# Zeroing a scratch table of expert rows: 19 stores in a setup block against 16 stores spread over an attention stage's context loop

## The chip, the cores and the metric

The kernel is one program on one core of a Trainium2 chip. The metric is device time in microseconds (us) of one execution; a kernel's time is the median over its runs. A core has TensorE (PE in the profile; its weight loads are PEld), VectorE (DVE), ScalarE (ACT), GpSimd (POOL) and SyncE (SP, which issues transfers). An engine's own queue is shown with a q behind the name (ACTq, SPq): transfers, waits and branches stand there. Transfers run on 16 DMA engines beside the compute engines; they are issued by SP and ACT, and the indirect ones by POOL.

## The reference, cut to what matters

The model is four layers of cross-attention to a context and a mixture of experts, on `x` of 32 x 64 tokens with 256 features (2048 tokens, in 16 tiles of 128). Each layer adds `tanh(g_xattn[l])` times its attention and `tanh(g_ffn[l])` times its experts' output:

```python
# layer 0, attention: 16 heads of 16; keys and values from ctx_1024 (32, 64, 128)
q = _ln(split(x_ln @ Wq + bq), qn_w, qn_b);  k = _ln(split(ctx @ Wk + bk), kn_w, kn_b)
x = x + tanh(g_xattn[0]) * (attn(q, k, v) @ Wo + bo)
# layer 0, experts: 8 experts, the best 2 per token
top_v, top_i = top_k(x_ln @ w_gate, 2);  w = softmax(top_v)
x = x + tanh(g_ffn[0]) * sum_j w[j] * expert[top_i[j]](x_ln)
```

Layers 1 to 3 are of the same form with other widths.

## The kernel before, in words

The program is a row of blocks. All five engines meet at a barrier at a block's end, and none starts the next block before the last of them is there. The first block loads `x`, layer 0's weights and bias vectors, and makes constants on POOL. The second is the setup of layer 0's attention, in `run_l0x`; the third is that attention itself (`narrow_attention`); then come the experts (`moe_part`, key `l0f`), and so on through layer 3.

The expert stage sorts tokens by expert: POOL writes each token's row to two places of a table in device memory, `expert_rows`, of 19456 rows of 256 numbers (19.9 MB), SP loads the table tile by tile, and results go back into it. Places that no token gets must hold zeros, so the whole table is zeroed once. `fill_rows` does it by copying a zeroed strip of `attn_w` (columns from 8192) into the table; each copy adds 16 to the semaphore `zero_fill`, and POOL's scatter and SP's next loads in `moe_part` wait for all of them.

Before the change this copy sits in the second block: POOL zeroes the strip, signals `route_consts`, and ACT issues 19 copies of 1 MB. POOL goes on with constants of the routing (`earlier`, `tile_starts`, `tile_ids`) and masks of the attention.

The third block works tile by tile in software-pipelined order. SP runs `load_contexts`: it loads the context of tile 0, then for each tile i waits until TensorE has transposed the context of tile i (`x_turned`; there is one buffer, `c_tok`) and loads that of tile i + 1. In tile 0 it also issues the weights of the next stage (`load_next`: the router, four pieces `wi`, one `wo`, 3 MB). Tiles 1 to 14 are a hardware loop, and tile 15 is written out. DVE normalizes `x`, POOL makes its inverse deviation (lines 202 and 205), PE transposes `xn` (line 214) and `c_tok` (line 217), ACT copies both to `xcT` (line 1726), and the projections, scores and softmax follow.

Of the kernel before, what the change touches and what calls it, by code (L numbers as in the profile page):

```python
# [12 lines left out]
F32 = mybir.dt.float32  # L13
U32 = mybir.dt.uint32
I32 = mybir.dt.int32
U8 = mybir.dt.uint8
ALU = mybir.AluOpType
# [3 lines left out]
P = 128  # L21
# [51 lines left out]
def flamingo_kernel(nc, io, out, parts):  # L73
    ctx = ExitStack()
    with ctx:
# [172 lines left out]
                     io["L0_xattn_" + name].rearrange("(a b d) -> a b d", a=1, b=1).broadcast_to([1, P // hd, hd]))  # L248


        with nc.Block() as block:
            @block.sync
            def _(sp):
                sp.dma_start(gates_raw[:, 0:4], io["g_xattn"].rearrange("(a g) -> a g", a=1).broadcast_to([P, 4]))\
                    .then_inc(weights_in["first"], 16)
                sp.dma_start(gates_raw[:, 4:8], io["g_ffn"].rearrange("(a g) -> a g", a=1).broadcast_to([P, 4]))\
                    .then_inc(weights_in["first"], 16)

                sp.dma_start(x[:, 0:GROUP, :], x_rows[:, 0:GROUP, :]).then_inc(x_first_in, 16)
                if parts[0] == "l0x":  # L260
                    load_l0x_products(sp)
                sp.dma_start(x[:, GROUP:TILES, :], x_rows[:, GROUP:TILES, :]).then_inc(x_rest_in, 16)
                if parts[0] != "l0x":
                    sp.wait_ge(x_first_in, 16)
                    sp.wait_ge(x_rest_in, 16)

            @block.gpsimd
            def _(pool):
                pool.memset(ident[:, :], 0.0).then_inc(setup, 1)
                pool.memset(ones[:, :], 1.0).then_inc(setup, 1)  # L270
                pool.memset(c_even[:, :, :], 0.0).then_inc(setup, 1)
                pool.memset(c_odd[:, :, :], 0.0).then_inc(setup, 1)
                pool.memset(minus_half[:, :], -0.5).then_inc(setup, 1)
                pool.memset(ln_eps[:, :], LN_EPS).then_inc(setup, 1)
                pool.memset(rms_eps[:, :], P * LN_EPS).then_inc(setup, 1)
                pool.memset(head_eps[:, :], 16 * 1e-6).then_inc(setup, 1)
                pool.iota(iota8[:, :], [[1, EXPERTS]], base=0, channel_multiplier=0,
                          allow_small_or_imprecise_dtypes=True).then_inc(setup, 1)
                pool.wait_ge(setup, 9)
                pool.affine_select(out=ident[:, :], in_=ident[:, :], compare_op=ALU.not_equal, fill=1.0, base=0,  # L280
                                   pattern=[[-1, P]], channel_multiplier=1).then_inc(setup, 1)

            @block.scalar
            def _(act):
                if parts[0] == "l0x":
                    load_l0x_vectors(act)
                act.wait_ge(weights_in["first"], 32)
                act.activation(tanh_g[:, :], gates_raw[:, :], ACT.Tanh).then_inc(gates_tanh, 1)

            @block.vector  # L290
            def _(dve):
                dve.wait_ge(gates_tanh, 1)
                dve.tensor_scalar(half_g[:, :], tanh_g[:, 4:8], 0.5, None, ALU.mult).then_inc(gates_scaled, 1)
                dve.tensor_scalar(quarter_g[:, :], tanh_g[:, 4:8], 0.25, None, ALU.mult).then_inc(gates_scaled, 1)
# [78 lines left out]
            dve.wait_ge(sem(s["maxima"]), at(s["maxima"], g, GROUP))  # L373
            dve.tensor_copy(tops_f[:, :, :], tops_i[:, :, 0:2]).then_inc(sem(s["maxima"]), 1)

        SLOT_CAP = BATCH * SEQ
        SLOT_TILES = 2 * BATCH * SEQ // P + EXPERTS - 1
        FILL = 2048
        FILL_ROWS = P * FILL // DIM
        SLOT_ROWS = -(-((EXPERTS - 1) * SLOT_CAP + SLOT_TILES * P) // FILL_ROWS) * FILL_ROWS  # L380
        expert_rows = nc.dram_tensor("expert_rows", (SLOT_ROWS, DIM), F32).ap()
        fills = SLOT_ROWS // FILL_ROWS
        zero_fill = ctx.enter_context(nc.semaphore("zero_fill"))
        route_consts = ctx.enter_context(nc.semaphore("route_consts"))
        earlier = sb("earlier", [P, P])
        slots = sb("slots", [P, TILES, 2], U32)
        shares = sb("shares", [P, 2, TILES])

        def fill_rows(queue):

            rows = expert_rows.rearrange("(p n) d -> p (n d)", p=P)
            for c in range(fills):
                queue.dma_start(rows[:, c * FILL:(c + 1) * FILL], attn_w[:, 8192:8192 + FILL]).then_inc(zero_fill, 16)

        def chunks_of(hid):

            n = -(-hid // P)
# [2 lines left out]
        def moe_part(layer, key, hid, nw):  # L400
# [62 lines left out]
            with nc.Block() as block:  # L463
                @block.sync
                def _(sp):
                    sp.wait_ge(zero_fill, 16 * fills)
                    load_next(sp, key)
                    sp.wait_ge(sem(sc_s), since(sc_s, 32 * TILES))
                    sp.wait_ge(sem(table_s), since(table_s, 9))
                    rows = {}  # L470

                    def load_tile(j):
                        rows[j] = sp.value_load(row_i[0:1, j:j + 1], min_val=0, max_val=SLOT_ROWS - P)
                        sp.dma_start(x_in[:, j % 4, :], expert_rows[bass.ds(rows[j], P), :]).then_inc(sem(x_loaded[j % 4]), 16)

                    def store_tile(j):
                        sp.wait_ge(sem(y_s), since(y_s, j + 1))
                        sp.dma_start(expert_rows[bass.ds(rows.pop(j), P), :], y_out[:, j % 4, :]).then_inc(sem(y_stored[j % 4]), 16)

                    for j in range(4):  # L480
                        load_tile(j)
                    for j in range(NT):
                        if j + 4 < NT:
                            sp.wait_ge(sem(in_turned), since(in_turned, j + 1))
                            load_tile(j + 4)
                        if j >= 2:
                            store_tile(j - 2)
                    store_tile(NT - 2)
                    store_tile(NT - 1)
# [140 lines left out]
                def _(pool):  # L630
# [28 lines left out]
                                out=expert_rows, out_offset=bass.IndirectOffsetOnAxis(ap=slots[:, i, n:n + 1], axis=0),  # L659
                                in_=xn_r[:, i, :], in_offset=None).then_inc(sem(sc_s), 16)  # L660

                    pool.wait_ge(zero_fill, 16 * fills)
                    for i in range(-3, TILES + 1):
                        if i + 3 < TILES:
                            inverse_spread(i + 3)
# [139 lines left out]
                            add_expert(i - 1, 1, both_in)  # L805
            block_ends()

        tile_starts = sb("tile_starts", [P, EXPERTS, TILES])
        tile_ids = sb("tile_ids", [P, SLOT_TILES])

        router = sb("router", [P, 4, KC, EXPERTS])

# [44 lines left out]
        def load_contexts(sp, key, s, rows_used=None):  # L857

            def tile(i):
                if not is_last(i):  # L860
                    load_context(sp, i + 1, s, s["turned"])
                if rows_used is not None:
                    load_context_rows(sp, i, s, rows_used)
                if first(i):
                    load_next(sp, key)
            load_context(sp, 0, s, s["turned"])
            over_tiles(sp, tile)

# [1133 lines left out]
        def run_l0x():  # L2002
# [4 lines left out]
            with nc.Block() as block:  # L2007
                @block.gpsimd
                def _(pool):
                    step = in_turn(pool, made)  # L2010
                    make_masks(pool, step, hd)
                    step(pool.memset(attn_w[:, 8192:8192 + FILL], 0.0))
                    pool.sem_inc(route_consts, 1)
                    step(pool.memset(o_all[:, 1536:2304], 0.0))
                    step(pool.memset(earlier[:, :], 1.0))
                    step(pool.affine_select(out=earlier[:, :], in_=earlier[:, :], compare_op=ALU.is_ge, fill=0.0, base=-1,
                                            pattern=[[1, P]], channel_multiplier=-1))
                    step(pool.iota(tile_starts[:, :, :], [[SLOT_CAP, EXPERTS], [P, TILES]], base=0, channel_multiplier=0,
                                   allow_small_or_imprecise_dtypes=True))
                    step(pool.iota(tile_ids[:, :], [[1, SLOT_TILES]], base=0, channel_multiplier=0,  # L2020
                                   allow_small_or_imprecise_dtypes=True))
                    step(pool.memset(key_side[:, :, :], 1.0))

                    step(pool.affine_select(out=key_side[:, :, :], in_=key_side[:, :, :], compare_op=ALU.is_ge, fill=0.0,
                                            base=main - 1, pattern=[[0, 2], [-1, SEQ]], channel_multiplier=SEQ))
                    step(pool.affine_select(out=key_side[:, :, :], in_=key_side[:, :, :], compare_op=ALU.is_ge, fill=0.0,
                                            base=SEQ - main, pattern=[[0, 2], [1, SEQ]], channel_multiplier=-SEQ))

                @block.scalar
                def _(act):  # L2030
                    act.wait_ge(route_consts, 1)
                    fill_rows(act)

                @block.tensor
                def _(pe):
# [370 lines left out]
```

## Time and the profile before

| What | us |
|---|---|
| median of 3 runs (2317.28 to 2322.22) | 2320.58 |
| the profiled execution's own time | 2319.88 |
| its span, first to last instruction | 2318.1 |
| lies around the span | 1.78 |
| mean granted TensorE clock | 0.856 |

The profiled execution lies 0.70 us under the median. The page also gives the busy time of each engine, in all and in 40 slices of the span (some 58 us each); the trace gives each instruction's start and duration and what released it.

### The profile page before, as it was taken

To read this page: it belongs to the slowest core of one execution; us is meant where nothing else is said; L and a number is where in the kernel's file an instruction comes from. 1 tells how busy PE (TensorE), PEld (TensorE's weight loads), DVE (VectorE), ACT (ScalarE), POOL (GpSimd) and SP (SyncE) were. 2 spreads that over 40 slices of the span, in tenths; PEclk is the share of its full clock that TensorE was granted. 3 is DMA by queue.
4 is the path that set the end of the run, shared out by engine and by line. 5 is a ranking of instruction groups with operands and counts; after the bars stand their busy time and mean duration, and the time that the engine had idled before them with its cause. 6 is when DMAs were issued, how large, how long until landed. Compare 5 with 4: busy or idle time off the path is not lost. (4 is left out here: it accounts for less than half of the span.)

```text
span 2318.1 us, 36405 instructions
## 1 busy us (share of the span) xinstructions
PE 1774.2 (77%) x11236; PEld 1281.2 (55%) x11236; DVE 1307.3 (56%) x3027; ACT 655.8 (28%) x1428; POOL 712.0 (31%) x986
## 2 busy tenths in 40 slices
PE   1688875845899999998497177777579459999986
PEld 0355544633566666665375144444446259999975
DVE  0688873434666666665333488888433345555554
ACT  0243330422333433332032133334023112222211
POOL 1565637132333333333701433333620320000000
PEclk9788875877999999998599588889579779999997
DMA  9300013433000000001132410000422210000001
GB/s 344 122 5 3 5 51 114 129 117 102 6 7 7 6 7 5 7 6 28 65 102 94 124 46 3 3 3 2 139 81 89 84 35 9 10 10 8 9 5 37
DMA packets 102715, 117.48 MB, mean 51 GB/s; under 512 B 19680, under 2 KB 92778, under 8 KB 99434
## 3 DMA queue, kind: packets, MB, share of 16 engines
q1 hardware_dynamic: 88182, 70.99, 9.8%
q0 software_dynamic: 9216, 25.18, 3.2%
q10 hardware_dynamic: 5236, 20.32, 2.3%
q8 instruction: 39, 0.64, 0.1%
q14 instruction: 42, 0.34, 0.1%
HBM read 66.51 MB, written 49.94 MB: 50 GB/s over the span
## 5 line engine op out<-in xcount | busy, mean ns | idle before, releaser
L677 POOL DMA_INDIRECT E<-expert_rows,slots x96 | 90.9, 947 | 343.4 <-DMA expert_rows<-o_all 315.1
L1641 PE MATMUL bank_s<-qk_all,o_all 128*64 128x512 f32 x384 | 141.4, 872 | 64.8 <-DVE E L1891 42.7
L549 PE MATMUL bank_p<-ffn_w,E 128*128 x468 | 171.5, 490 | 0.0
L1581 POOL TENSOR_TENSOR qk_all<-o_all,head_mask 128x512 f32<-128x512 f32 (+1 forms) x64 | 111.1, 1756 | 159.1 <-ACT o_all L1745 126.7
L202 POOL TENSOR_TENSOR var<-mv,ln_eps 128x1 f32<-128x1 f32 x64 | 17.5, 273 | 411.7 <-DVE mv L184 411.7
L1155 POOL TENSOR_TENSOR rnorm<-ssq_e,minus_half 128x4 f32<-128x4 f32 x128 | 128.9, 1007 | 10.1
L767 DVE COPY PT<-bank_s 128x128 f32<-128x128 f32 (+2 forms) x117 | 44.3, 379 | 154.9 <-PE bank_s L559 154.9
L1153 POOL TENSOR_TENSOR ssq_e<-ssq,rms_eps 128x4 f32<-128x4 f32 x128 | 26.9, 210 | 332.2 <-DVE ssq L1167 332.2
L1167 DVE TENSOR_REDUCE ssq<-stage 128x4 f32<-128x512 f32 x128 | 87.8, 686 | 70.2 <-ACT stage L1097 64.1
L982 PE MATMUL bank_p<-attn_w,xcT 128*128 128x512 f32 x256 | 124.6, 610 | 0.6 <-ACT xcT L1090 0.6
L1295 PE MATMUL bank_p<-xcT,attn_w 128*128 128x128 f32 x1024 | 123.6, 280 | 1.2 <-ACT xcT L1371 1.2
L1295 PEld LDWEIGHTS bank_p<-xcT,attn_w 128*128 128x128 f32 x1024 | 120.1, 195 | 3.6 <-ACT xcT L1371 1.8
L1174 DVE TENSOR_TENSOR qn<-bank_p,rnorm 128x512 f32<-128x512 f32 x128 | 88.1, 689 | 60.1 <-POOL rnorm L1155 57.9
L1032 PE MATMUL bank_y<-attn_w,o_all 128*128 128x256 f32 x512 | 118.4, 380 | 0.8 <-DVE o_all L1203 0.8
L1032 PEld LDWEIGHTS bank_y<-attn_w,o_all 128*128 128x128 f32 x512 | 97.2, 190 | 33.6 <-issue 21.5
L1346 PE MATMUL bank_y<-attn_w,o_all 128*128 128x256 f32 x512 | 113.1, 379 | 0.0
L1097 ACT ACTIVATE stage<-bank_p 128x512 f32<-128x512 f32 x128 | 76.3, 596 | 115.5 <-PE bank_p L982 104.4
L993 PE MATMUL bank_t<-ident,qn 128*128 128x128 f32 x512 | 83.0, 285 | 32.8 <-DVE qn L1174 31.8
L1759 ACT ACTIVATE E<-E 128x512 f32<-128x512 f32 x96 | 60.5, 630 | 167.9 <-DVE E L1891 167.9
L1346 PEld LDWEIGHTS bank_y<-attn_w,o_all 128*128 128x128 f32 x512 | 97.3, 190 | 13.2
L658 POOL DMA_INDIRECT expert_rows<-qk_all,slots x96 | 96.0, 1000 | 27.4 <-issue 27.0
L1641 PEld LDWEIGHTS bank_s<-qk_all,o_all 128*64 128x64 f32 x384 | 30.4, 178 | 132.6 <-DVE E L1891 63.0
(314 smaller groups left out, 4071.2 us busy)
## 6 DMA issues: line engine op xcount, KB each, us to landing
expert_rows<-attn_w ACTq DMA_DIRECT2D x19, 1024.0 KB, 16.8
E<-expert_rows SPq DMA_DIRECT2D x117, 128.0 KB, 2.0
expert_rows<-o_all SPq DMA_DIRECT2D x117, 128.0 KB, 1.7
c_tok<-in_ctx_dram SPq DMA_DIRECT2D x64, 64.0 KB, 1.8
attn_w<-in_L_xattn_Wq_dram SPq DMA_DIRECT2D x2, 2048.0 KB, 7.7
attn_w<-in_L_xattn_Wo_dram SPq DMA_DIRECT2D x2, 2048.0 KB, 16.4
ffn_w<-in_L_ffn_wi_dram SPq DMA_DIRECT2D x4, 512.0 KB, 14.7
c_even<-in_ctx_dram SPq DMA_DIRECT2D x32, 64.0 KB, 2.3
```

The lines of the kernel that those rows point to most:

```text
L549: mm = pe.matmul(bank_p[j % 2][:, 0:2 * hid], x_inT[:, j % 2, k, :], ffn_w[:, bass.ds(experts[j] * (2 * hid) + k * EXPERTS * 2 * hid, 2 * ...
L658: pool.indirect_dma_start(out=expert_rows, out_offset=bass.IndirectOffsetOnAxis(ap=slots[:, i, n:n + 1], axis=0), in_=xn_r[:, i, :], in_of ...
L677: pool.indirect_dma_start(out=y_pair[:, i % 4, n, :], out_offset=None, in_=expert_rows, in_offset=bass.IndirectOffsetOnAxis(ap=slots[:, i, ...
L982: mm = pe.matmul(bank_p[0][:, :], xcT[:, k, :], wq[:, k, cols], start=(k == 0), stop=(k == KC - 1))
L1032: mm = pe.matmul(bank_y[:, 0:DIM], OT[:, h, :], w2[:, h, :], start=(h == 0), stop=(h == 15))
L1155: pool.tensor_tensor(rnorm[:, c], ssq_e[:, c], minus_half[:, 0:4], ALU.pow).then_inc(sem(rn), 1)
L1167: dve.tensor_reduce(ssq[:, 4 * j:4 * j + 4], stage[:, j % 2, :].rearrange("p (h d) -> p h d", h=4), AX, ALU.add).then_inc(sem(sqs), 1)
L1174: dve.tensor_tensor(qn[:, j % 2, :].rearrange("p (h d) -> p h d", h=4), bank_p[j % 2][:, :].rearrange("p (h d) -> p h d", h=4), rnorm[:, 4 ...
L1295: mm = pe.matmul(bank_p[j % 2][:, h * P:(h + 1) * P], m[:, k, 4 * j + h, :], xcT[:, k, :], start=(k == 0), stop=(k == KC - 1))
L1346: mm = pe.matmul(bank_y[:, 0:DIM], OT[:, 8 * g + h, :], w2[:, 8 * g + h, :], start=(g == 0 and h == 0), stop=(g == 1 and h == 7))
L1581: eng.tensor_tensor(kb[:, f, b, :, :], qkT_n[:, 2 + f, b * SEQ:(b + 1) * SEQ].unsqueeze(1).broadcast_to([P, in_half, SEQ]), head_mask[:, 0 ...
L1641: mm = pe.matmul(bank_s[g % 2][rows, :], qkT_n[:, f, rows], kb[:, f, b, h0:h0 + 8, :], start=True, stop=True)
```

## The change

`expert_rows` and what goes with it are now declared ahead of the first block. The three routing constants and the zeroed strip are made by POOL at the end of the first block. ACT's part of the second block is gone, and so are POOL's five instructions there. The table is zeroed in 16 pieces of 2432 numbers per partition in place of 19 of 2048 (the table has 19456 rows either way), each issued by SP at the end of one turn of `load_contexts` of the first attention stage; in the hardware loop the address comes from the loop's counter. The waits on `zero_fill` are for 16 copies now.

```diff
+        SLOT_ROWS = -(-((EXPERTS - 1) * SLOT_CAP + SLOT_TILES * P) // (P * 8)) * P * 8
+        FILL = SLOT_ROWS * DIM // P // TILES
...
+        def fill_rows(queue, i):
+
+            rows = expert_rows.rearrange("(p n) d -> p (n d)", p=P)
+            queue.dma_start(rows[:, bass.ds(i * FILL, FILL)], attn_w[:, 8192:8192 + FILL]).then_inc(zero_fill, 16)
+
         with nc.Block() as block:
...
+                pool.memset(earlier[:, :], 1.0).then_inc(setup, 1)
+                pool.iota(tile_starts[:, :, :], [[SLOT_CAP, EXPERTS], [P, TILES]], base=0, channel_multiplier=0,
+                          allow_small_or_imprecise_dtypes=True).then_inc(setup, 1)
+                pool.iota(tile_ids[:, :], [[1, SLOT_TILES]], base=0, channel_multiplier=0,
+                          allow_small_or_imprecise_dtypes=True).then_inc(setup, 1)
+                pool.memset(attn_w[:, 8192:8192 + FILL], 0.0).then_inc(setup, 1)
+                pool.wait_ge(setup, 14)
+                pool.affine_select(out=earlier[:, :], in_=earlier[:, :], compare_op=ALU.is_ge, fill=0.0, base=-1,
+                                   pattern=[[1, P]], channel_multiplier=-1).then_inc(setup, 1)
...
-        FILL = 2048
-        FILL_ROWS = P * FILL // DIM
...
-        def fill_rows(queue):
-
-            rows = expert_rows.rearrange("(p n) d -> p (n d)", p=P)
-            for c in range(fills):
-                queue.dma_start(rows[:, c * FILL:(c + 1) * FILL], attn_w[:, 8192:8192 + FILL]).then_inc(zero_fill, 16)
...
-                    sp.wait_ge(zero_fill, 16 * fills)
+                    sp.wait_ge(zero_fill, 16 * TILES)
...
-                    pool.wait_ge(zero_fill, 16 * fills)
+                    pool.wait_ge(zero_fill, 16 * TILES)
...
                 if first(i):
                     load_next(sp, key)
+                if key == "l0x":
+                    fill_rows(sp, i)
...
-                    step(pool.memset(attn_w[:, 8192:8192 + FILL], 0.0))
-                    pool.sem_inc(route_consts, 1)
                     step(pool.memset(o_all[:, 1536:2304], 0.0))
-                    step(pool.memset(earlier[:, :], 1.0))
-                    step(pool.affine_select(out=earlier[:, :], in_=earlier[:, :], compare_op=ALU.is_ge, fill=0.0, base=-1,
-                                            pattern=[[1, P]], channel_multiplier=-1))
-                    step(pool.iota(tile_starts[:, :, :], [[SLOT_CAP, EXPERTS], [P, TILES]], base=0, channel_multiplier=0,
-                                   allow_small_or_imprecise_dtypes=True))
-                    step(pool.iota(tile_ids[:, :], [[1, SLOT_TILES]], base=0, channel_multiplier=0,
-                                   allow_small_or_imprecise_dtypes=True))
                     step(pool.memset(key_side[:, :, :], 1.0))
...
-                @block.scalar
-                def _(act):
-                    act.wait_ge(route_consts, 1)
-                    fill_rows(act)
```

On ACT, the end of the first block, the second block and the start of the attention stage stand as follows before the change (the first branch ends the first block, the row that waits on a `..._release` semaphore enters a block).

```order
L288 ACTIVATE tanh_g<-gates_raw 128x8 [waits w_first]
L251 UNCONDITIONAL_BRANCH
L2029 UNCONDITIONAL_BRANCH [waits barrier_Pool_Activation_PE_DVE_SP_release]
L393 DMA expert_rows<-attn_w 128x2048 [waits route_consts]
L393 DMA expert_rows<-attn_w 128x2048 x18
L2007 UNCONDITIONAL_BRANCH
L1720 UNCONDITIONAL_BRANCH [waits barrier_Pool_Activation_PE_DVE_SP_release]
L1726 ACTIVATE xcT<-bank_t 128x384 [waits x_turned]
```

In the changed kernel the same place of ACT has these rows.

```order
L315 ACTIVATE tanh_g<-gates_raw 128x8 [waits w_first]
L269 UNCONDITIONAL_BRANCH
L1728 UNCONDITIONAL_BRANCH [waits barrier_Pool_Activation_PE_DVE_SP_release]
L1734 ACTIVATE xcT<-bank_t 128x384 [waits x_turned]
```

The 19 copies are gone from ACT, which has nothing left to do in the second block.

On SP, the end of tile 0's turn and the hardware loop over tiles 1 to 14 of the attention stage's contexts (up to the block's end) stand like this before the change.

```order
L848 DMA c_tok<-in_ctx_dram 128x128 [waits x_turned]
L142 DMA router<-in_L_ffn_w_gate_dram 128x2x8
L142 DMA ffn_w<-in_L_ffn_wi_dram 128x8x128 x4
L142 DMA ffn_w<-in_L_ffn_wo_dram 128x8x256
L54 UNCONDITIONAL_BRANCH
L54 ISA
L848 ISA [waits x_turned]
L848 DMA c_tok<-in_ctx_dram 128x128
L54 REGISTER_ALU
L54 COMPARE_AND_BRANCH
L1587 UNCONDITIONAL_BRANCH
```

The same place of SP in the changed kernel, from `wi` on:

```order
L142 DMA ffn_w<-in_L_ffn_wi_dram 128x8x128 x4
L142 DMA ffn_w<-in_L_ffn_wo_dram 128x8x256
L267 DMA expert_rows<-attn_w 128x2432
L54 UNCONDITIONAL_BRANCH
L54 ISA
L854 ISA [waits x_turned]
L854 DMA c_tok<-in_ctx_dram 128x128
L267 ISA
L267 DMA expert_rows<-attn_w 128x2432
L54 REGISTER_ALU
L54 COMPARE_AND_BRANCH
L267 DMA expert_rows<-attn_w 128x2432
```

One copy into the table now follows the weights in tile 0, one follows each context in the loop, and the last one, of tile 15, follows the loop with no wait ahead of it.

On POOL, the second block reads like this before the change, from the second mask on.

```order
L1989 AFFINE_SELECT head_mask<-head_mask 128x8 [waits l0_masks]
L2012 MEMSET attn_w 128x2048 [waits l0_masks]
L2014 MEMSET o_all 128x768 [waits l0_masks]
L2015 MEMSET earlier 128x128 [waits l0_masks]
L2016 AFFINE_SELECT earlier<-earlier 128x128 [waits l0_masks]
L2018 IOTA tile_starts 128x128 [waits l0_masks]
L2020 IOTA tile_ids 128x39 [waits l0_masks]
L2022 MEMSET key_side 2x128 [waits l0_masks]
L2024 AFFINE_SELECT key_side<-key_side 2x128 [waits l0_masks]
L2026 AFFINE_SELECT key_side<-key_side 2x128 [waits l0_masks]
```

In the changed kernel POOL's first block ends with five more instructions, and the second has five fewer.

```order
L298 AFFINE_SELECT ident<-ident 128x128 [waits setup]
L300 MEMSET earlier 128x128
L301 IOTA tile_starts 128x128
L303 IOTA tile_ids 128x39
L305 MEMSET attn_w 128x2432
L307 AFFINE_SELECT earlier<-earlier 128x128 [waits setup]
L269 UNCONDITIONAL_BRANCH
L2016 UNCONDITIONAL_BRANCH [waits barrier_Pool_Activation_PE_DVE_SP_gather]
L1993 MEMSET head_mask 128x8
L1994 MEMSET o_all 128x512 [waits l0_masks]
L1995 AFFINE_SELECT head_mask<-head_mask 128x8 [waits l0_masks]
L1997 AFFINE_SELECT head_mask<-head_mask 128x8 [waits l0_masks]
```

The strip that the copies read is thus ready before the first block's barrier.

## Rows read from the trace of the kernel before

**Rows 1.** The page's slices: share of the DMA engines' time, in tenths.

```profile
DMA  9300013433000000001132410000422210000001
```

**Rows 2.** Waits from 0 to 330 us: engine, tile, line, releaser; total, times, longest.

```profile
DVE st L182 <- PEq L2007: 26.1, 1, 26.1
...
PE bank_t L217 <- DMA c_tok<-in_ctx_dram: 4.4, 1, 4.4
```

**Rows 3.** Timeline, 0 to 80 us: start, duration, engine, line, operation, count [idle before].

```profile
13.99 0.21 ACT L288 ACTIVATE tanh_g<-gates_raw 128x8 f32<-128x8 f32 x1
...
16.02 1.80 POOL L2012 MEMSET attn_w<- 128x2048 f32 x1
...
17.89 0.15 DVE L2047 TENSOR_SCALAR norm_cols<-norm_cols 128x3 f32<-128x3 f32 x1
17.90 25.73 ACTq L393 DMA_DIRECT2D expert_rows<-attn_w  x19
17.98 0.74 POOL L2014 MEMSET o_all<- 128x768 f32 x1 [0.15 <-POOL attn_w L2012]
...
19.99 0.19 POOL L2022 MEMSET key_side<- 2x128 f32 x1
...
20.61 0.28 POOL L2026 TENSOR_SCALAR_AFFINE_SELECT key_side<-key_side 2x128 f32<-2x128 f32 x1
```

**Rows 4.** Line 2007, the second block's barrier: duration ns min/median/max, start us.

```profile
L2007 DVEq DRAIN  x1: 1002/1002/1002, 17.1 to 17.1; - x1
...
L2007 ACTq DRAIN  x1: 158/158/158, 43.7 to 43.7; - x1
```

**Rows 5.** Timeline, 43 to 52 us: the attention stage's start, columns as in Rows 3.

```profile
44.10 0.43 DVE L182 BATCH_NORM_STATS2 st<-x 128x6 f32<-128x256 f32 x1 [26.06 <-PEq L2007]
...
46.27 0.69 PE L214 MATMUL bank_t<-ident,xn 128*128 128x128 f32 x2 [29.44 <-DVE xn L191]
...
51.34 0.48 PE L217 MATMUL bank_t<-ident,c_tok 128*128 128x128 f32 x1 [4.37 <-DMA c_tok<-in_ctx_dram]
```

**Rows 6.** Line 393, the 19 copies: issue ns min/median/max; then issue to landing.

```profile
L393 ACTq DMA_DIRECT2D expert_rows<-attn_w x19: 362/1276/3187, 17.9 to 41.4; - x19
...
DMA to landing us min/median/max: 3.9/16.8/27.1
```

**Rows 7.** Windows, 18 to 80 us: busy of PE, PEld, DVE, ACT, POOL; clock, DMA share, GB/s.

```profile
18.00:44.00 26.00, 0.00 (x0) 0.00 (x0) 0.04 (x1) 0.00 (x0) 2.42 (x8) 1.00 0.99 407
44.00:60.00 16.00, 8.78 (x18) 4.95 (x19) 2.15 (x6) 1.06 (x5) 0.75 (x2) 1.00 1.02 417
60.00:80.00 20.00, 10.15 (x25) 5.80 (x24) 4.52 (x11) 2.95 (x9) 9.20 (x8) 0.66 0.96 300
```

**Rows 8.** Timeline of SP alone, 40 to 330 us, columns as in Rows 3.

```profile
52.23 1.26 SPq L142 DMA_DIRECT2D router<-in_L_ffn_w_gate_dram  x1
...
69.82 1.68 SPq L142 DMA_DIRECT2D ffn_w<-in_L_ffn_wo_dram  x1
```

**Rows 9.** Tile `c_tok`, 44 to 345 us: ns min/median/max, first and last start; landing.

```profile
L848 SPq DMA_DIRECT2D c_tok<-in_ctx_dram x16: 332/333/1691, 44.1 to 284.3; - x16
...
L217 PE MATMUL bank_t<-ident,c_tok x16: 272/273/476, 51.3 to 299.8; 128*128 128x128 f32 x16
...
DMA to landing us min/median/max: 1.7/1.8/7.5
```

**Rows 10.** Timeline, 78 to 112 us: third context's transpose, and projection matmuls.

```profile
89.01 0.27 PE L217 MATMUL bank_t<-ident,c_tok 128*128 128x128 f32 x1
...
90.06 1.03 PE L1605 MATMUL bank_p<-attn_w,xcT 128*128 128x256 f32 x4
```

**Rows 11.** The first projection, from the timeline of 0 to 80 us.

```profile
52.39 2.07 PE L1605 MATMUL bank_p<-attn_w,xcT 128*128 128x256 f32 x4 [0.58 <-ACT xcT L1726]
```

**Rows 12.** Lines 1849 (DVE) and 1814 (POOL), whole stage: ns min/median/max, first and last start.

```profile
L1849 DVE TENSOR_TENSOR qn<-bank_p,mean_n x16: 691/692/692, 59.7 to 307.5; 128x512 f32<-128x512 f32 x16
...
L1814 POOL TENSOR_TENSOR rnorm<-ssq_e,minus_half x16: 5437/5438/5773, 65.8 to 310.0; 128x32 f32<-128x32 f32 x16
```

**Rows 13.** Timeline, 310 to 345 us: the expert stage's first instruction on POOL.

```profile
339.02 0.14 POOL L631 IOTA o_all<- 128x8 f32 x1 [16.06 <-POOLq L1587]
```

More of the change, by code:

```diff
@@ L248, in load_l0x_vectors @@
                      io["L0_xattn_" + name].rearrange("(a b d) -> a b d", a=1, b=1).broadcast_to([1, P // hd, hd]))
+        SLOT_CAP = BATCH * SEQ
+        SLOT_TILES = 2 * BATCH * SEQ // P + EXPERTS - 1
+        SLOT_ROWS = -(-((EXPERTS - 1) * SLOT_CAP + SLOT_TILES * P) // (P * 8)) * P * 8
+        FILL = SLOT_ROWS * DIM // P // TILES
+        expert_rows = nc.dram_tensor("expert_rows", (SLOT_ROWS, DIM), F32).ap()
+        zero_fill = ctx.enter_context(nc.semaphore("zero_fill"))
+        earlier = sb("earlier", [P, P])
+        slots = sb("slots", [P, TILES, 2], U32)
+        shares = sb("shares", [P, 2, TILES])
+        tile_starts = sb("tile_starts", [P, EXPERTS, TILES])
+        tile_ids = sb("tile_ids", [P, SLOT_TILES])
+        def fill_rows(queue, i):
+            rows = expert_rows.rearrange("(p n) d -> p (n d)", p=P)
+            queue.dma_start(rows[:, bass.ds(i * FILL, FILL)], attn_w[:, 8192:8192 + FILL]).then_inc(zero_fill, 16)
         with nc.Block() as block:
@@ L374, in two_best @@
             dve.tensor_copy(tops_f[:, :, :], tops_i[:, :, 0:2]).then_inc(sem(s["maxima"]), 1)
-        SLOT_CAP = BATCH * SEQ
-        SLOT_TILES = 2 * BATCH * SEQ // P + EXPERTS - 1
-        FILL = 2048
-        FILL_ROWS = P * FILL // DIM
[L380 to L387, printed above, removed]
-        def fill_rows(queue):
-            rows = expert_rows.rearrange("(p n) d -> p (n d)", p=P)
-            for c in range(fills):
-                queue.dma_start(rows[:, c * FILL:(c + 1) * FILL], attn_w[:, 8192:8192 + FILL]).then_inc(zero_fill, 16)
         def chunks_of(hid):
@@ L806, in moe_part @@
             block_ends()
-        tile_starts = sb("tile_starts", [P, EXPERTS, TILES])
-        tile_ids = sb("tile_ids", [P, SLOT_TILES])
         router = sb("router", [P, 4, KC, EXPERTS])
```

## The prediction

> **What bounds the kernel now.** I read the page's slices first. The DMA engines are 90% busy or more in the first slice of some 58 us and 30% in the second, and then almost idle for three slices [rows 1]. So the zeroing, the one large transfer at the start, is crammed into the first eighty microseconds or so.
>
> Next the waits up to 330 us. The longest single wait on DVE is 26.1 us, once, for the barrier that ends the second block. Further down PE waits 4.4 us, once, for a context to arrive [rows 2]. The timeline says what was late at that barrier. The other engines are through with the second block at about 18 to 21 us, and ACT issues its 19 copies from 17.90 for 25.73 us, until 43.63 [rows 3]. Its drain at 43.7 is the last one in [rows 4], and DVE starts the attention stage at 44.10 [rows 5]. During those 26 us PE and ACT compute nothing, DVE and POOL only finish their setup, and the DMA engines run at 407 GB/s [rows 7]. The reader is to see that it is not the copying that holds the barrier but ACT's issuing of it: one copy takes 0.36 us to issue at best, and 1.28 us in the median, with landing times up to 27.1 us [rows 6]. Issue keeps pace with a full queue. The transfers themselves go on until about 78 us, behind the attention's first tile.
>
> The second loss follows from the same queue. SP issues the first context at the block's start, but it is transposed only at 51.34, after 4.37 us of waiting [rows 5]. From there on the stage's first tiles are a chain of PE, DVE, ACT and POOL, and no later context is waited for [rows 2].
>
> **Parts of the change and their cost.** *The barrier.* With ACT empty in the second block, DVE and POOL set its end. DVE's last instruction ends at 18.04, and its drain, 1.00 us from 17.1, at 18.1 [rows 3, 4]. POOL loses the strip (1.80) and four constants; what stays behind the strip's old start of 16.02 is 0.74 for `o_all` and the `key_side` instructions, the last three in the block, which took from 19.99 to 20.89 [rows 3]. That makes 16.02 + 0.74 + 0.9 and some gaps, about 17.7, and with its drain some 18.0. DVE at 18.1 is the last. From ACT's drain (43.7 + 0.16 = 43.84) to DVE's first instruction at 44.10 it took 0.26 us [rows 4, 5], so DVE starts at about 18.4 in place of 44.10: **25.7 us** earlier.
>
> *The first context.* With the table's copies gone from the start, the context has idle DMA engines. Undisturbed ones land 1.8 us after issue [rows 9], so this one at some 20.2. PE's transposes of `xn` began 2.17 us after DVE and took 0.69 [rows 5], and end at 21.2 now; the context is there about 1 us before. The wait of 4.37 us goes: together **30.1 us**. I keep 25.7 as the lower bound, for a context that is as late as before.
>
> *POOL in the first block.* The strip takes 1.80 x 2432/2048 = 2.14, and the four constants took from 18.72 (the end of `o_all`) to 19.99, 1.3 us [rows 3]: some 3.4 us more. It is hidden behind ACT, whose table load and tanh end at 14.20 [rows 3] and set the first block's end. Without that cover it would cost 3.4.
>
> *Contexts and weights in tile 0.* SP now issues the first fill behind the 3 MB of weights and ahead of the third context. That is the place where the moved copies could hurt. Tile 0's transpose is over at 21.7, so the second context, which stands ahead of the weights, is as early as before relative to the stage. Issuing the six transfers of the weights took from 52.23 to 71.50, 19.3 us, while the queues were full [rows 8]; with nothing ahead of them it should be less, at 0.33 a transfer at best [rows 9] 2 us. I take 2 to 19.3 us. Then comes the fill's issue, 0.36 to 3.19 [rows 6]. The third context is issued between 34.2 (when the second has been transposed) and 44.9 us. At the worst landing seen in this stage, 7.5 us [rows 9], and 1.245 MB (2432 x 128 x 4 bytes) of fill ahead at 417 GB/s [rows 7], 3.0 us, it is there by 55.4. PE wanted it at 89.01 [rows 10], which is 58.9 after the shift. Hidden at the upper bound, with 3.5 us to spare, and with some 20 to spare at the lower.
>
> *Contexts in the loop.* The third context is transposed at 89.01 and the last at 299.8 [rows 9, 10]: 13 tiles in 210.8 us, 16.2 us a tile. A tile's fill is issued right behind its context and needs 3.0 us at 417 GB/s, or 3.9 to 5 with its fixed part by the fastest landing of 1 MB [rows 6]. The next context comes 16 us later. It would have to wait only if a fill took over 16 us, and PE would feel it only past about 30. Cost 0.
>
> The Trainium skill speaks against this move: "DMA: Bandwidth & Descriptors", section "Queues, rings and completion order", says that SP and ACT each own one row of rings, that descriptors of one row are consumed in ring order, and that the DMA engines take turns between rows. By that, the fills were kept apart from the contexts before and now stand in one line with them. The trace shows little of that advantage: in its own row a context still took up to 7.5 us beside ACT's copies [rows 9]. By the rule the sum loses 3 us a tile only if a context is wanted as soon as it is issued, which no tile here does.
>
> *Engines beside the fills.* The fills keep the DMA engines busy for 16 x 3.0 = 48 us of the attention stage, as they did before from 44 to about 78. If DMA slowed the engines, the same instruction would be longer at 60 us than later. Line 1849 on DVE is 691 to 692 ns in all 16 tiles, and line 1814 on POOL 5437 to 5773, its first at 65.8 among them [rows 12]. I take 0; the upper bound is what rounding allows, under 1 us.
>
> *The end of the table.* Fill 15 follows fill 14 with no wait, behind the last context, which SP issued at 284.3 [rows 9] and now would at 254. The experts start at 339.02 [rows 13], now 309. With 5 us for each of two fills there are 45 us to spare, so `zero_fill` delays neither SP nor POOL.
>
> **The sum.** 2319.88 of the profiled execution (span 2318.1 and 1.78 around it) minus 25.7 and 4.4 is **2289.8**. The median was 0.7 above that execution, so I say 2290.
>
> **The rivals.**
>
> *Only the barrier is won* (25.7 us, 2294). The first context is again late, say because `x`'s last 1.5 MB is still landing. For it: only about 1 us of margin. Against: that load was issued before 8 us. Chance 0.07.
>
> *TensorE's clock.* In the first tiles the matmuls are slow: line 1605 takes 2.07 for four at 52.39 and 1.03 at 90.06 [rows 10, 11], twice the pace, which is what 1.2 and 2.4 GHz would do. The granted clock reads 1.00 from 44 to 60 and 0.66 from 60 to 80 [rows 7], so the first figure does not describe those matmuls. PE stood idle for 29.44 us ahead of this stage [rows 5] and will stand idle for some 4. If full clock came from its start, its 18.9 us of work between 44 and 80 [rows 7] would halve: up to 9.5 us more, as far as it lies on the chain, so 2281 to 2290. Against: PE has done almost nothing before either way. Chance 0.05.
>
> *The fills slow the tiles*, the side on which the change loses. Place: the 48 us of the stage with busy DMA engines. To lose, the 16 tiles must give back 30 us, 1.9 each, and as a fill lasts 3.0, the engines would have to run over 60% longer while it streams; or one fill would have to take over 30 us, which is 41 GB/s. By rows 12 neither. At half that price it is 2305. Chance 0.05 for 2300 to 2315, 0.03 for past 2325.
>
> *Nothing is won*: the block's end is held by something else, or the 30 us come back as a wait for `zero_fill` at 309. The first has no row for it (18.1 is the next latest); the second needs 45 us of delay in the fills. Chance 0.03.
>
> **How the numbers follow.** My forecast, 2285 to 2294 around 2290, has 0.77. The range that leaves out under 2 in 10 takes in the context's rival and some cost of the fills, and part of the clock's: 2283 to 2300. A measurement of this kernel can tell about 0.2%, 4.6 us, from no change. Faster by more than that (below 2316) are all cases but the last two: 0.94; within it 0.03; slower 0.03.
>
> **What the profile after would show.** ACT issues no transfer in the second block, and DVE's statistics start near 18.4. The transpose of the first context follows that of `xn` with no wait, near 21.2. SP's third context is issued by 45 and not waited for. Each fill lands within 5 us or so, 16 small humps of DMA activity 16 us apart. Line 1849 is still 692 ns, and POOL enters the experts near 309. It would make me wrong if PE or ACT waited for a context in the loop, if a tile took longer than 16.2 us, or if SP still issued weights when the third context was due.

## The result and the profile after

The changed kernel takes 2287.38 us in the median of 4 runs (2285.62 to 2297.3), the kernel before 2320.65 beside it. The ratio is 0.9867 with a 95% interval of 0.9837 to 0.9898: 33.3 us less by the medians, where 30 were forecast. The ratio stands for 30.9 us (0.0133 of 2320.65), and so nearly do the means of the runs, 2289.42 and 2320.20, which are 30.8 apart: the one run of 2297.3 parts them from the medians, so the 3 us above the forecast are not clear of the noise. The profiled execution took 2288.07, 31.8 less than that of before, with a span of 2286.3.

The page's slices of the changed kernel, DMA engines' share in tenths, answer to [rows 1]: the hump of 9 and 3 is now spread over the first five slices (the fills, as the copies of the strip into the table are called, are issued from 28.7 to 252.3 us). From the sixth slice on the digits are those of the experts, which start in it in both kernels.

```profile
DMA  5221132423000000001233400001222200000001
```

Of the waits of the changed kernel from 0 to 310 us (engine, tile, line, releaser; total, times, longest), the one for the second block's barrier answers to 26.1 in [rows 2]. None for a context is left in the list.

```profile
DVE st L182 <- PEq L2015: 0.3, 1, 0.3
```

The timeline of the changed kernel from 0 to 70 us answers to [rows 3], [rows 5] and [rows 11] (start, duration, engine, line, operation, count, idle before).

```profile
2.95 2.11 POOL L305 MEMSET attn_w<- 128x2432 f32 x1
...
13.57 0.21 ACT L315 ACTIVATE tanh_g<-gates_raw 128x8 f32<-128x8 f32 x1
...
17.01 0.28 POOL L2025 TENSOR_SCALAR_AFFINE_SELECT key_side<-key_side 2x128 f32<-2x128 f32 x1
...
17.78 0.16 DVE L2041 TENSOR_SCALAR norm_cols<-norm_cols 128x3 f32<-128x3 f32 x1
18.22 3.49 SPq L854 DMA_DIRECT2D c_tok<-in_ctx_dram  x2
18.26 0.43 DVE L182 BATCH_NORM_STATS2 st<-x 128x6 f32<-128x256 f32 x1 [0.32 <-PEq L2015]
...
20.44 0.69 PE L214 MATMUL bank_t<-ident,xn 128*128 128x128 f32 x2 [3.50 <-DVE xn L191]
...
20.92 0.42 PE L217 MATMUL bank_t<-ident,c_tok 128*128 128x128 f32 x1
...
21.92 2.07 PE L1613 MATMUL bank_p<-attn_w,xcT 128*128 128x256 f32 x4 [0.58 <-ACT xcT L1734]
```

The strip takes 2.11 us in the first block, beside ACT, which is done only at 13.78. The second block's last compute instruction is DVE's, at 17.94, and the attention stage starts at 18.26 in place of 44.10. The transpose of the first context follows that of `xn` at 20.92, where it waited until 51.34 before.

SP's own timeline, 15 to 330 us, answers to [rows 8]; the second and the third block of lines are from the summaries of line 267 (the fills) and of `c_tok` from 10 to 330 us (duration in ns min/median/max, first and last start; landing).

```profile
21.76 0.43 SPq L142 DMA_DIRECT2D router<-in_L_ffn_w_gate_dram  x1
22.23 4.70 SPq L142 DMA_DIRECT2D ffn_w<-in_L_ffn_wi_dram  x4
26.97 1.64 SPq L142 DMA_DIRECT2D ffn_w<-in_L_ffn_wo_dram  x1
28.65 2.01 SPq L267 DMA_DIRECT2D expert_rows<-attn_w  x1
34.50 0.37 SPq L854 DMA_DIRECT2D c_tok<-in_ctx_dram  x1
35.05 0.36 SPq L267 DMA_DIRECT2D expert_rows<-attn_w  x1
```

```profile
L267 SPq DMA_DIRECT2D expert_rows<-attn_w x16: 349/351/2012, 28.7 to 252.3; - x16
...
DMA to landing us min/median/max: 4.3/4.4/9.7
```

```profile
L217 PE MATMUL bank_t<-ident,c_tok x16: 272/273/421, 20.9 to 267.9; 128*128 128x128 f32 x16
...
DMA to landing us min/median/max: 1.7/1.8/4.0
```

With nothing queued ahead, the weights take 6.9 us of issue and not 19.3. The third context is issued at 34.50, the moment the second has been transposed, and no context lands later than 4.0 us after issue. A fill takes 0.35 us to issue and 4.4 to land in the median; the slowest landing, 9.7, is that of the first fill, which stands behind the weights. Line 1849 of before is line 1857 now, still 691 to 692 ns, and POOL enters the experts at 306.55 [rows 12, 13]:

```profile
L1857 DVE TENSOR_TENSOR qn<-bank_p,mean_n x16: 691/692/692, 29.3 to 275.0; 128x512 f32<-128x512 f32 x16
```

```profile
306.55 0.14 POOL L639 IOTA o_all<- 128x8 f32 x1 [15.98 <-POOLq L1595]
```

So the gain is 25.84 us at the stage's start, 30.42 at the first context, 32.47 at the experts' start and 31.8 at the end.

### The profile page after: what moved, and what is told of

Same layout as the page of the kernel before. It is cut to its first block and busy times, and to the rows that moved or that the text cites. A ratio compares the mean times of both kernels' runs of the same rounds, so it can differ in the third digit from the quotient of the medians.

```text
span 2286.3 us, 36429 instructions
## 1 busy us (share of the span) xinstructions
PE 1772.3 (78%) x11236; PEld 1278.9 (56%) x11236; DVE 1306.4 (57%) x3027; ACT 656.5 (29%) x1428; POOL 712.6 (31%) x986
## 5 line engine op out<-in xcount | busy, mean ns | idle before, releaser
L1161 POOL TENSOR_TENSOR ssq_e<-ssq,rms_eps 128x4 f32<-128x4 f32 x128 | 26.9, 210 | 331.9 <-DVE ssq L1175 331.9
```

## The experiments

The order is that of the questions: which half of the change pays, what held ACT, where the fills may stand, whether they cost anything, and what TensorE's clock does.

**Constants alone.** ACT keeps the copies, in the second block, but 16 of them, and the strip is ready.

```diff
-                if key == "l0x":
-                    fill_rows(sp, i)
...
+                @block.scalar
+                def _(act):
+                    for c in range(TILES):
+                        fill_rows(act, c)
```

> Half of the change: constants and zeroed strip made in the first block, but the 16 copies (static addresses) issued by ACT in the second block. If ACT's issue against a full queue holds the barrier, the copies only start when ACT enters the block, 14.4 us in place of 17.9, and everything keeps its wait: 2319.9 - 3.5 = 2316, the attention stage starts near 40.6, and the first context is still waited for, some 4 us. If the constants on POOL were what held the block, 2290.

Measured: 2315.12 us, ratio 0.9971 (0.996 to 0.9981). From the timeline of this kernel, 12 to 60 us:

```profile
14.44 22.41 ACTq L267 DMA_DIRECT2D expert_rows<-attn_w  x16
...
37.32 0.43 DVE L182 BATCH_NORM_STATS2 st<-x 128x6 f32<-128x256 f32 x1 [19.31 <-PEq L2013]
...
44.91 0.48 PE L217 MATMUL bank_t<-ident,c_tok 128*128 128x128 f32 x1 [4.72 <-DMA c_tok<-in_ctx_dram]
```

ACT holds the barrier again, and the first context waits 4.72 us. The stage starts at 37.32, earlier than the 40.6 expected: ACT is through in 22.41 us with 16 copies, against 25.73 with 19 of the same bytes in all. The early start gives 3.5 us and the smaller number of copies the other 3.3.

**Fewer copies.** The same, with 4 copies of 5.0 MB.

```diff
-        FILL = SLOT_ROWS * DIM // P // TILES
+        FILL = SLOT_ROWS * DIM // P // 4
...
-                    for c in range(TILES):
+                    for c in range(4):
                         fill_rows(act, c)
```

> As the kernel with the constants alone moved (16 copies by ACT in the second block, 22.4 us of issue from 14.44, stage start 37.3), but the table is zeroed by 4 copies of 5.0 MB. If ACT's issue is held by a queue that is full by bytes, the same 19.9 MB hold it as long: issue ends near 37 and the time is 2315. If it goes by copies, at the 1.3 us that each took after the first, issue ends near 19.5, the stage starts near 20, the first context still waits some 4 us or more and the third too: about 2300.

Measured: 2307.92 us (2301.4 to 2312.08), ratio 0.9947 (0.9929 to 0.9964). From its timeline, 13 to 60 us:

```profile
14.75 3.29 ACTq L267 DMA_DIRECT2D expert_rows<-attn_w  x4
...
18.51 0.43 DVE L182 BATCH_NORM_STATS2 st<-x 128x6 f32<-128x256 f32 x1 [0.48 <-PEq L2013]
...
34.71 0.48 PE L217 MATMUL bank_t<-ident,c_tok 128*128 128x128 f32 x1 [13.34 <-DMA c_tok<-in_ctx_dram]
```

It is not the bytes that hold the issue: the same 19.9 MB take 3.29 us, and the barrier is free at 18.5, as in the changed kernel. But now the copies stand in front of the first context, which is waited for 13.34 us (and three contexts 17.8 in all), where some 4 or more were expected, so that 12.9 us of the gain are left by the medians, less than half. A barrier without a wait is not enough; the traffic has to be out of the contexts' way too. That ACT's copies have a row of rings of their own did not protect the contexts: the turn-taking between rows of which "DMA: Bandwidth & Descriptors" of the Trainium skill speaks ("Queues, rings and completion order") let 13 us of waiting pass here, behind large copies, and 4 to 5 behind small ones. The summary of `c_tok` in this kernel, 10 to 340 us, has the slowest landing:

```profile
DMA to landing us min/median/max: 1.7/1.7/16.2
```

**Copies alone.** The loop of the changed kernel, with strip and constants in the second block as before.

```diff
...
-                pool.memset(attn_w[:, 8192:8192 + FILL], 0.0).then_inc(setup, 1)
...
+                    step(pool.memset(attn_w[:, 8192:8192 + FILL], 0.0))
                     step(pool.memset(o_all[:, 1536:2304], 0.0))
+                    step(pool.memset(earlier[:, :], 1.0))
...
```

> The other half: the 16 copies in the context loop on SP, but strip and constants made by POOL in the second block as before. POOL's last instruction there then ends at 20.9 as before, so the stage starts at about 21.4 in place of 18.3: 3.1 us later than the changed kernel, 2287.4 + 3.1 = 2290.5. If the place of the early clock rise in the first tiles is a matter of when the stage starts, the shift at the experts' start is not 3.1 but between 1 and 6. If POOL's constants cost nothing: 2287.4.

Measured: 2294.56 us (2291.78 to 2296.28), ratio 0.9888 (0.987 to 0.9907). From the timeline of this kernel, 13 to 60 us:

```profile
20.44 0.28 POOL L2024 TENSOR_SCALAR_AFFINE_SELECT key_side<-key_side 2x128 f32<-2x128 f32 x1
...
21.24 0.43 DVE L182 BATCH_NORM_STATS2 st<-x 128x6 f32<-128x256 f32 x1 [2.67 <-PEq L2006]
```

POOL now ends last and the stage starts 2.98 us later than in the changed kernel, as expected (3.1). The medians lie 7.2 us apart and the profiled executions 3.7 (2291.78 and 2288.07); the stage itself was 3.8 longer here, of which more below. So the constants and the strip are worth some 3 us at the stage's start, here where POOL ends last, and much the same with the constants alone, where the ready strip let ACT start 3.5 us earlier.

**All copies in tile 0.**

```diff
-                if key == "l0x":
-                    fill_rows(sp, i)
+                if key == "l0x" and first(i):
+                    for c in range(TILES):
+                        fill_rows(sp, c)
```

> All 16 copies issued by SP in tile 0, behind the next stage's weights and ahead of the third context; nothing else differs from the changed kernel. If transfers of SP go in line, 3 MB of weights at 300 GB/s (10 us) and 19.9 MB at 417 GB/s (48 us) stand ahead of the third context, issued from 22 on: it lands near 80, and PE wants it at 56.8: a wait of some 23 us, 2310. If a context gets past the copies, 2287.

Measured: 2314.32 us, ratio 0.9974 (0.996 to 0.9989). One line of its waits, 0 to 320 us:

```profile
PE bank_t L217 <- DMA c_tok<-in_ctx_dram: 22.3, 1, 22.3
```

The third context comes 22.3 us late, against 23 worked out from bytes and rates; it lands 0.2 us behind the last copy (50.1 + 31.8 and 49.3 + 32.4, issue and time to landing), so what SP issues goes in line. That agrees with the ring order of "DMA: Bandwidth & Descriptors" of the Trainium skill ("Queues, rings and completion order"). The time is 26.9 us longer than that of the changed kernel by the medians and 23.6 in the profiled executions. Spreading the copies over the loop is what makes them free. This run also shows how long SP takes to issue such copies: the second to the ninth (window 30.2 to 34.0 us), then the next six (34.2 to 49 us).

```profile
L267 SPq DMA_DIRECT2D expert_rows<-attn_w x8: 432/458/489, 30.1 to 33.6; - x8
```

```profile
L267 SPq DMA_DIRECT2D expert_rows<-attn_w x6: 2412/2500/2509, 34.1 to 46.7; - x6
```

**Copies from ACT in the loop.** The line per tile moves from `load_contexts` to the head of ACT's `tile`.

```diff
-                if key == "l0x":
-                    fill_rows(sp, i)
...
                     def tile(i):
+                        if key == "l0x":
+                            fill_rows(act, i)
                         spread_v(i)
```

> The copies in the same loop, one a tile, but issued by ACT at the head of its tile and so in ACT's own queue, not in the line of the contexts. If a fill is done long before the next context, the queue does not matter: 2287 plus at most 16 x 0.35 us of issue on ACT where it lies on the chain, so 2285 to 2293. If the line on SP costs the contexts something, this is faster than the changed kernel by up to 3 us a tile.

Measured: 2288.39 us, ratio 0.9861 (0.9842 to 0.9879), the same as the changed kernel. The summary of `c_tok` in this kernel gives the landing of the contexts:

```profile
DMA to landing us min/median/max: 1.7/1.7/1.9
```

The latest context lands after 1.9 us and not 4.0, and it is worth nothing, since PE wants it 16 us after issue.

**Twice the traffic.** Each tile copies a second piece into a table that nothing reads, and the experts wait for 32 copies.

```diff
...
                 if key == "l0x":
                     fill_rows(sp, i)
+                    fill_rows(sp, i, spare_rows)
```

> Every piece is copied twice, the second time into another table of the same size that nothing reads; the experts wait for 32 copies. The DMA engines are busy for 6 us a tile in place of 3. If the fills lie wholly beside the chain, within 2 us of the changed kernel: 2285 to 2290. If DMA traffic slows the engines, the time grows by what the first set costs too: at a tenth of 48 us, 2292.

Measured: 2287.5 us, ratio 0.986 (0.9844 to 0.9877). The changed kernel, run again beside it:

> The changed kernel once more, as the measure for these two: 2285 to 2290, with the attention stage's start at 18.3 and the experts' start within 2 us of 306.5.

2287.13 us, ratio 0.9871 (0.9854 to 0.9888). The counterpart of line 1849 in the kernel with double traffic:

```profile
L1860 DVE TENSOR_TENSOR qn<-bank_p,mean_n x16: 691/692/692, 29.3 to 277.1; 128x512 f32<-128x512 f32 x16
```

Another 19.9 MB beside the attention costs nothing that shows.

**PE busy before the stage.** 60 matmuls whose result nothing reads in the first block, 14 + 8 in the second.

```diff
+            @block.tensor
+            def _(pe):
+                pe.wait_ge(setup, 2)
+                for n in range(60):
+                    pe.matmul(bank_y[:, 0:P], ones[:, :], ones[:, :], start=True, stop=True)
...
```

> The changed kernel with 60 matmuls of a table of ones on PE in the first block and 14 + 8 in the second, whose result nothing reads, so that PE is not idle before the attention stage. If the slow matmuls of the first tile come from PE's idleness before it, the first projections take about 1.05 us in place of 2.07 for four, and the 6.4 us of PE work before 28.3 shrink by some 3: 2282 to 2285. If the clock falls again in the gap of 2 us before the first transpose, or does not rise, 2287 as before.

Measured: 2293.51 us, ratio 0.989 (0.9873 to 0.9906). From its timeline, 10 to 60 us:

```profile
23.15 0.43 DVE L182 BATCH_NORM_STATS2 st<-x 128x6 f32<-128x256 f32 x1 [1.28 <-PEq L2021]
...
25.33 0.44 PE L214 MATMUL bank_t<-ident,xn 128*128 128x128 f32 x2 [2.47 <-DVE xn L191]
...
25.60 0.27 PE L217 MATMUL bank_t<-ident,c_tok 128*128 128x128 f32 x1
...
26.45 2.08 PE L1619 MATMUL bank_p<-attn_w,xcT 128*128 128x256 f32 x4 [0.58 <-ACT xcT L1740]
```

I had made the filler too long: it held both blocks, and the stage starts 4.9 us late. It still answers the question. The first transposes, after a pause of 2.47 us, are fast (0.44 us for two, against 0.69), and the projections behind them, after 0.58 us more, are slow again. The windows of this kernel (length, busy PE, PEld, DVE, ACT, POOL, granted clock, DMA share, GB/s) show the granted clock at the upper level of 2.4 GHz up to there, while PE worked 0.55 of 3.25 us, and at half of it, the lower level, behind. What is gained before the stage does not last into it.

```profile
23.15:26.40 3.25, 0.55 (x3) 0.31 (x3) 1.02 (x3) 0.49 (x2) 0.75 (x2) 0.99 0.07 20
26.40:33.00 6.60, 6.55 (x13) 3.60 (x14) 0.13 (x1) 0.57 (x5) 0.00 (x0) 0.50 0.88 225
```

**PE busy inside the first tile.** 40 such matmuls in one gap, 20 in the next.

```diff
...
                     turn_x(1)
+                    keep_busy(40)
                     turn_qk(0)
                     project_qk(1)
+                    keep_busy(20)
```

> The changed kernel with 40 matmuls of ones on PE ahead of the first transpose of qn (a gap of 7.3 us) and 20 ahead of the first scores (a gap of 4.4 us), whose result nothing reads. If the slow matmuls of the first tile are a matter of PE's idleness in those gaps, the second projections take some 1.03 us for four in place of 1.9, and the scores start 2 to 3 us earlier: 2284. If the stage's later scatter of the clock outweighs that, or the filler is in the way, 2285 to 2290.

Measured: 2289.95 us (2283.03 to 2296.85), ratio 0.9864 (0.984 to 0.9889). From PE's timeline, 18 to 62 us, and POOL's at the experts' start:

```profile
43.20 1.03 PE L1613 MATMUL bank_p<-attn_w,xcT 128*128 128x256 f32 x4
...
55.05 0.27 PE L217 MATMUL bank_t<-ident,c_tok 128*128 128x128 f32 x1
```

```profile
307.87 0.14 POOL L639 IOTA o_all<- 128x8 f32 x1 [17.39 <-POOLq L1595]
```

The projections run at twice the pace, as expected, and the third context is transposed at 55.05 in place of 56.78. But the experts start 1.3 us later than in the changed kernel. The gain is real in the tile and not to be seen at the stage's end, so no faster version came out of it. One execution does not show whether the matmuls of ones cost it or the scatter of this stage, 4 to 5 us between profiles (see below), covers it.

## Why the prediction was right, point by point

*The barrier* (25.7 us): 25.84. DVE's end at 17.94 sets it, with POOL just ahead. The step behind it, that ACT's issue keeps pace with a full queue, was wrong for most of the copies. Four copies of the same bytes took 3.29 us to issue and not 25, so it is not the bytes that hold it. In the kernel before, a copy took 1.28 us in the median, when the transfer of 1.05 MB at 417 GB/s takes some 2.5, and the landing times grew from 3.9 to 27.1 us [rows 6, 7]: the queue was filling. Only the last three copies (line 393, 38 to 44 us) come near the pace of the transfers:

```profile
L393 ACTq DMA_DIRECT2D expert_rows<-attn_w x3: 1482/2185/3187, 36.7 to 41.4; - x3
```

SP, with all copies in tile 0, issued eight in 0.43 to 0.49 us each and the next six in 2.4 to 2.5. So issue does fall to the pace of the transfers, but only after sixteen copies of 1.05 MB from ACT and nine of 1.245 from SP; why ACT needed 1.3 us a copy before that, and SP 0.46, is open. The term was right because it was read from the row and did not rest on the cause.

*The first context* (4.4): 30.42 minus 25.84 is 4.6. It was there with time to spare; PE did not wait. Both the copies with ACT in front of it (4.72) and the four large ones (13.34) bring the wait back, so its cause is shown.

*Tile 0's weights and first fill* (hidden, by 3.5 us at the upper bound): issue took 6.9 us, nearer the lower bound of 2 than 19.3, and the third context was issued without delay. The cover was smaller than worked out: PE transposed the third context at 56.78 and not 58.9, which would have left 1.4 us at the upper bound. The kernel with all copies in tile 0 shows the price when the cover is gone, 22.3 us.

*Contexts in the loop and engines beside the fills* (0): shown by copies from ACT, which changed nothing, and by twice the traffic, which cost nothing that shows. One reading of the rows was off: the copies of before did not go on until 78 us. The last of them landed at 68.5 (41.4 + 27.1, [rows 6]), and what follows is the weights and a context. No term rests on it.

*POOL in the first block* (hidden): the strip took 2.11 us against 2.14 worked out. The strip and the constants are worth 2.98 us at the stage's start, shown by the kernel with the copies alone.

*TensorE's clock.* This rival had 0.05, and a fifth of its price (1.9 of 9.5 us) appeared in the profiled execution. The timelines of before (70 to 80 us, then DVE at 79) and after (40 to 50) show where:

```profile
74.80 1.22 PE L1608 MATMUL bank_p<-attn_w,ones 1*128 1x256 f32 x2
...
79.21 0.69 DVE L1843 TENSOR_REDUCE mean_n<-bank_p 128x32 f32<-128x512 f32 x1 [7.21 <-PE bank_p L1614]
```

```profile
44.33 0.75 PE L1616 MATMUL bank_p<-attn_w,ones 1*128 1x256 f32 x2
...
46.80 0.69 DVE L1851 TENSOR_REDUCE mean_n<-bank_p 128x32 f32<-128x512 f32 x1 [5.28 <-PE bank_p L1622]
```

Up to 74.80 the two run 30.47 us apart; from there PE is faster after, and DVE's next step is 32.41 apart: 1.9 us. PE had been idle for over 7 us ahead of this stretch of work in both (until 72.05 and 41.57). The granted clock is 0.50, the lower level of 1.2 GHz, in the window of before from 72.00 to 79.20, and 1.00, the upper level, in that of after from 44.50 to 47.80 (columns as above):

```profile
72.00:79.20 7.20, 7.12 (x16) 4.09 (x16) 0.00 (x0) 1.26 (x3) 2.04 (x2) 0.50 0.91 254
```

```profile
44.50:47.80 3.30, 2.26 (x8) 1.14 (x8) 0.93 (x3) 0.00 (x0) 1.61 (x2) 1.00 0.00 0
```

It is no property of the change, though. In the second profile of the same kernel that matmul is slow again (PE's timeline, 15 to 90 us), and its stage is nevertheless the shorter one:

```profile
44.28 1.22 PE L1616 MATMUL bank_p<-attn_w,ones 1*128 1x256 f32 x2
```

The windows of the whole attention stage, from DVE's first instruction to POOL's entry into the experts, of before, after, the changed kernel again, double traffic, copies alone and PE busy before the stage (columns as above):

```profile
44.10:339.02 294.92, 227.78 (x1296) 140.43 (x1296) 219.19 (x480) 102.19 (x256) 157.62 (x112) 0.82 0.13 46
```

```profile
18.26:306.55 288.29, 223.29 (x1296) 137.99 (x1296) 218.67 (x480) 102.44 (x256) 157.81 (x112) 0.85 0.22 84
```

```profile
18.20:305.78 287.58, 219.75 (x1296) 136.83 (x1296) 218.17 (x480) 102.35 (x256) 158.02 (x112) 0.85 0.22 84
```

```profile
18.30:308.67 290.37, 227.62 (x1296) 140.60 (x1296) 219.07 (x480) 102.36 (x256) 157.60 (x112) 0.82 0.38 152
```

```profile
21.24:313.29 292.05, 230.76 (x1296) 142.15 (x1296) 219.47 (x480) 102.33 (x256) 158.31 (x112) 0.80 0.22 83
```

```profile
23.15:312.20 289.05, 224.35 (x1296) 137.86 (x1296) 219.87 (x480) 102.35 (x256) 157.54 (x113) 0.81 0.22 84
```

Without the wait of 4.37 the stage of before is 290.55 long. The other engines' work is nearly the same in all of them; the length goes with the time that PE was busy with the same 1296 matmuls, from 219.75 us in the shortest stage to 230.76 in the longest. With nearly equal busy PE, the stage of before without the wait and that of double traffic are 0.2 us apart, so the traffic does not show here either. The granted clock averaged over the stage is a poorer guide: it is 0.81 with PE busy before the stage, whose 289.05 us are shorter than both lengths at 0.82. In the changed kernel it reads 1.00 in the window from 20.44 to 44.30, where four projection matmuls still took 2.07 us at 21.92, twice the later 1.03, so that part of its 0.85 does not describe the matmuls.

That is a scatter of 4 to 5 us in this stage alone, and later stages add theirs: the gain stood at 34.4 us at the second layer's experts (SP's first weight load there, 1080.18 against 1045.78) and at 31.8 at the end. The scatter is as large as what lies between 30.1 and the 33.3 us of the medians, and as the 4 us that the copies alone lost beyond their 3; that it is the cause of either is not shown.

## What to carry to other kernels

An engine that only issues transfers can hold a barrier as well as one that computes: look at the issue time of a queue, per copy, before taking "the transfer is hidden" for granted. "DMA: Bandwidth & Descriptors" of the Trainium skill, section "Issuing engines are not separate DMA queues", calls issue time usually small beside the transfer; here it was 25.7 us, half of the 50.6 us from the first copy's issue to the last one's landing (17.9 to 41.4 + 27.1, [rows 6]), and it was the whole stall at the barrier. Put bulk traffic that is wanted late in pieces behind the small loads of a loop, one a turn, so that each piece is through before the next small load; in one burst the same bytes made one context 22 us late. And when a setup block is freed of one engine's work, the next engine's work sets its end, so move that too.

## What the runs showed of the hardware that was not expected

ACT needed 1.3 to 1.4 us a copy for copies of 1.05 and 1.245 MB alike (25.73 us for 19, 22.41 for 16), and 3.29 us for four of 5.0 MB. SP issued eight copies of 1.245 MB in a burst in 0.46 us each and the next six in 2.50 each; in the loop, with an idle queue, a copy took 0.35. A context of 64 KB in SP's queue took 16.2 us to land behind ACT's four large copies and up to 7.5 behind its small ones [rows 9], against 1.7 to 1.8 undisturbed. And PE kept at work through the first tile's gaps ran its second projections in 1.03 us in place of 1.92 (line 1613 at 42.48 in the changed kernel) without the stage's end coming earlier.
